# Second expert weights held in SBUF and addressed by TensorE through a register, instead of streamed beside the first weights

## The edit

`wring` holds the first weights alone, 256 KB a slot, loaded straight from the input `w1`. All second weights are loaded once into `w2_s` in SBUF, 16 KB of each partition, while `wring` shrinks by 8 KB of each partition. `wcat` is gone. A slot of the ring is free again after the up products of its block, no longer after the down products. For each block TensorE reads the expert's number from `eb` into a register and addresses the four pieces of the second weights through it.

```diff
-        wring = sb("wring", [P, WR, 2, FF])
+        wring = sb("wring", [P, WR, FF])
+        w2_s = sb("w2_s", [P, E * FC, P])
...
-        wcat = nc.dram_tensor("wcat", [E, P, 2 * FF], F32).ap()
...
-                    sp.wait_ge(*run_pe.at(f"dn{at}", before))
+                    sp.wait_ge(*run_pe.at(f"up{at}", before))
                 e = sp.value_load(eb[ly][0:1, RUNS[r][1], b:b + 1], min_val=0, max_val=E - 1)
-                sp.dma_start(wring[:, n % WR].rearrange("p a f -> p (a f)"),
-                             wcat[bass.ds(e, 1)].rearrange("o p f -> p (o f)")).then_inc(w_ring[n % WR], 16)
+                sp.dma_start(wring[:, n % WR], w1[bass.ds(e, 1)].rearrange("o p f -> p (o f)")).then_inc(w_ring[n % WR], 16)
...
             for e in range(E):
-                sp.dma_start(wcat[e][:, 0:FF], w1[e]).then_inc(w_cat, 16)
-                sp.dma_start(wcat[e][:, FF:2 * FF].rearrange("f (k d) -> f k d", k=FC),
-                             w2[e].rearrange("(k f) d -> f k d", f=P)).then_inc(w_cat, 16)
+                sp.dma_start(w2_s[:, e * FC:(e + 1) * FC], w2[e].rearrange("(k f) d -> f k d", f=P)).then_inc(w_cat, 16)
...
-            sp.wait_ge(w_cat, 16 * 2 * E)
...
-                    last = pe.matmul(hb[b % 2][:, f], wring[:, n % WR, 0, f], xT[:, b % 2], start=True, stop=True)
+                    last = pe.matmul(hb[b % 2][:, f], wring[:, n % WR, f], xT[:, b % 2], start=True, stop=True)
...
             def block_down(r, b):
 
-                n = FIRST[r] + b
+                ly, g = RUNS[r]
+                if b == 0:
+                    pe.wait_ge(*route_dve[ly].at("eb", g))
+                    if r == 0:
+                        pe.wait_ge(w_cat, 16 * E)
+                e = pe.value_load(eb[ly][0:1, g, b:b + 1], min_val=0, max_val=E - 1)
                 pe.wait_ge(*run_act.at(f"h{b}", r))
                 for k in range(FC):
                     f = slice(k * P, (k + 1) * P)
-                    last = pe.matmul(hb[b % 2][:, 0:P], hid[:, b % 2, f], wring[:, n % WR, 1, f], start=(k == 0), stop=(k == FC - 1))
+                    w = w2_s[:, bass.ds(e * FC + k, 1)].rearrange("p o d -> p (o d)")
+                    last = pe.matmul(hb[b % 2][:, 0:P], hid[:, b % 2, f], w, start=(k == 0), stop=(k == FC - 1))
```

## The computation

```python
gate_logits = x @ gate_w
top_vals, top_idx = jax.lax.top_k(gate_logits, TOP_K)
top_w = jax.nn.softmax(top_vals.astype(jnp.float32), axis=1)
combine = jnp.einsum('tke,tk->te', jax.nn.one_hot(top_idx, NUM_EXPERTS), top_w)
h = jax.nn.relu(jnp.einsum('td,edf->etf', x, w1))
expert_out = jnp.einsum('etf,efd->etd', h, w2)
final = jnp.einsum('etd,te->td', expert_out, combine)
...
x = x + attn(layernorm(x))
x = x + ffn(layernorm(x))
x = x + scan(layernorm(x))
x = x + ffn(layernorm(x))
```

## Where the time went without the edit

| what | value |
|---|---|
| time, median of 3 runs | 1338.59 us (1332.65 to 1342.34) |
| the profiled execution | 1335.95 us, span 1334.2 us |
| TensorE busy | 1083.2 us, 81% |
| VectorE, ScalarE, GpSimd busy | 64%, 54%, 41% |
| mean granted TensorE clock | 0.829 |
| moved by DMA | 155.86 MB, mean 117 GB/s |
| up products (L1432) | 1528 of 128x128, 212.2 us busy |
| down products (L1441) | 1528 of 128x128, 194.9 us busy |
| ring load | 191 of 512.0 KB, 4.5 us from issue to landing |

### Profiler output for the unedited kernel

The page is one execution under the profiler, slowest core; times in us unless marked ns, Lnnn a source line. Parts: engine busy times, 40 slices in busy tenths (PEclk is TensorE's granted clock), DMA queues, the critical chain, the costliest instruction groups (busy, mean ns, idle before and its releaser), DMA issues. The chain is left out here.

```text
span 1334.2 us, 19769 instructions
## 1 busy us (share of the span) xinstructions
PE 1083.2 (81%) x5797; PEld 808.1 (61%) x5797; DVE 851.4 (64%) x2958; ACT 723.0 (54%) x2042; POOL 540.9 (41%) x584
## 2 busy tenths in 40 slices
PE   3778789978989869898984879879899899796682
PEld 2445468746666534466752557757777687585672
DVE  3656766676887887698778666556556566653421
ACT  3777677677777857587664434434444445341120
POOL 3200220035354456644346856233453464552512
PEclk9555569965999975699887789989999899898986
DMA  9100236423333120233312145354453663565872
GB/s 265 52 0 1 79 93 182 127 65 98 105 117 110 32 67 25 66 107 115 107 34 75 32 140 176 110 158 141 129 167 99 202 205 120 156 199 172 251 219 75
DMA packets 105707, 155.86 MB, mean 117 GB/s; under 512 B 10016, under 2 KB 75680, under 8 KB 105472
## 3 DMA queue, kind: packets, MB, share of 16 engines
q1 hardware_dynamic: 92720, 134.31, 33.1%
q0 software_dynamic: 8528, 18.19, 4.7%
q10 hardware_dynamic: 4352, 2.10, 0.5%
HBM read 129.52 MB, written 29.23 MB: 119 GB/s over the span
## 5 line engine op out<-in xcount | busy, mean ns | idle before, releaser
L598 POOL TENSOR_TENSOR rings<-Rs_b,Abc 128x512 f32<-128x512 f32 x128 | 163.4, 1279 | 336.3 <-DVE Pw L996 334.6
L812 ACT ACTIVATE hid<-h_bank 128x512 f32<-128x512 f32 x191 | 113.3, 598 | 294.5 <-PE h_bank L1432 294.2
L740 ACT ACTIVATE sc_bank<-sc_bank,nmx_b 128x256 f32<-128x256 f32 x512 | 228.1, 448 | 60.9 <-DVE nmx_b L941 60.2
L1346 PE MATMUL sc_bank<-Pw,upto 128*128 128x512 f32 x256 | 159.6, 709 | 94.0 <-DVE Pw L996 93.6
L1432 PE MATMUL h_bank<-xT,wring 128*128 128x128 f32 x1528 | 212.2, 295 | 12.2 <-DVE xT L1124 9.7
L1432 PEld LDWEIGHTS h_bank<-xT,wring 128*128 128x128 f32 x1528 | 194.5, 206 | 26.6 <-DVE xT L1124 19.8
L941 DVE TENSOR_REDUCE nmx_b<-sc_bank 128x2 f32<-128x512 f32 x256 | 172.8, 683 | 54.6 <-PE sc_bank L1287 53.2
L1441 PE MATMUL h_bank<-wring,hid 128*128 128x128 f32 x1528 | 194.9, 281 | 3.0 <-ACT hid L812 2.9
L1441 PEld LDWEIGHTS h_bank<-wring,hid 128*128 128x128 f32 x1528 | 183.6, 195 | 6.2 <-ACT hid L812 4.5
L1133 DVE COPY eos<-h_bank 128x128 f32<-128x128 f32 x191 | 53.9, 288 | 199.5 <-PE h_bank L1441 199.0
L662 POOL DMA_INDIRECT gbuf<-yg,pos x128 | 124.6, 974 | 132.4 <-DMA yg<-eos 64.4
(11 more groups left out here) (173 smaller groups left out, 1485.9 us busy)
## 6 DMA issues: line engine op xcount, KB each, us to landing
wring<-wcat SPq DMA_DIRECT2D x191, 512.0 KB, 4.5
stage<-xg SPq DMA_DIRECT2D x41, 256.0 KB, 5.6
yg<-eos SPq DMA_DIRECT2D x41, 256.0 KB, 5.4
wcat<-in_w SPq DMA_DIRECT2D x16, 256.0 KB, 5.3
X<-in_x SPq DMA_DIRECT2D x16, 128.0 KB, 5.3
xg<-xnb,pos POOLq DMA_INDIRECT x128
gbuf<-yg,pos POOLq DMA_INDIRECT x128, 4.1
out<-X ACTq DMA_DIRECT2D x16, 128.0 KB
```

The lines of the kernel that those rows point to most:

```text
L598: pool.tensor_tensor(exp_slot(k).rearrange("p (n d) -> p n d", d=D), Rs[:, c].unsqueeze(1).broadcast_to([P, 4, D]), Abc[:, s].rearrange("p ...
L740: last = act.activation(s[:, c * L:(c + 1) * L], s[:, c * L:(c + 1) * L], ACT.Exp, bias=nmx_b[:, b % 2, c, r:r + 1], accum_out=Z_b[:, b % ...
L812: act.activation(hid[:, b % 2], hb[b % 2][:], ACT.Relu).then_inc(*run_act.done(f"h{b}", r))
L1346: last = pe.matmul(sc[2 + k % 2][:], w[:], v, start=(m == 0), stop=(m == len(products) - 1))
```

## Timing with the edit

The edit cost 0.6% of the run time.

With the change the kernel takes 0.6% longer: ratio 1.006 to the kernel before, 95% interval 1.0042 to 1.0077 (medians 1343.6 and 1336.12 us, 27 runs each). That is about 8 us lost, where 3 to 5 us gained were forecast. The profiled execution took 1340.36 us, span 1338.6 us.

The account below looks back on a forecast made before the run. The prediction took TensorE to bound the kernel from 800 us on, with transfers also holding it up at the end. 1338.6 - 11 (smaller transfers) + 6 (register work) = 1333.6; it predicted 1333 us, range 1314 to 1369.

Parts of the forecast that it names:

- The bound: From 800 us on, TensorE limits the kernel, busy for 434 of 534 us; at the end transfers hold it up too.
- The exposed register work: TensorE's register loads and address settings: 0.05 us exposed for each of 118 late blocks, little before, 6 us lost.
- The sum for all blocks: Register work on TensorE's sequencer over all 191 blocks, hidden or not: 134 us.
- The price of the work: One block's register load and four addresses on TensorE, estimated from SyncE's load start to transfer issue: 0.71 us.
- The cover: Most register work passes under down products already handed to TensorE; the sixteen of a pair of blocks take 2.0 us.
- The gain of the smaller transfers: Half the bytes of 191 ring loads (512 KB become 256 KB): 11 us gained in all.
- The ring waits: TensorE's waits for the ring of weights from 1200 us on, 2.0 us: all counted as gained.
- the two late refills of the stage: Staged rows after 1200 us land earlier with 1 MB less at 210 GB/s: 4 us gained each.
- less contention: Smaller transfers disturb others less elsewhere in the kernel: 1 us gained.
- The initial copy through DRAM: Early copy of the weights, dropped by the change; its place on the path not shown, so nothing counted.
- The rival: Sequencer has no lead after its waits; half of 0.71 us shows per late block, 42 us, about 1369 us; slower by over 1%: 0.30.

## Afterwards

### Why the prediction was wrong

The main cause of the loss: between the two down blocks of a pair, TensorE's sequencer (the part of the engine that decodes and issues its instructions) sets four addresses and loads the next block's register, 1.1 us or more in a row, while the products of one block cover only 0.9 to 1.0 us. So the engine stands idle there: 11.0 us in all for 0.2 before. With both loads of a pair moved ahead of the wait for the first block's hidden rows (ScalarE's output, which the down products multiply), these gaps were gone and the kernel was 0.8% faster than with the change as it stands. The prediction said 3 to 5 us faster; measured was 0.6% slower, 8 us of 1336 (interval 0.42% to 0.77%). The clock is not the cause: the mean granted in the profiled execution was 0.841, for 0.829 before.

- **The bound was named rightly.** TensorE was called the limit of the late part. Doing each register load twice made the kernel 55 us longer for 52 us more idle time ahead of its down products.
- **The exposed register work was sized wrongly: the step that failed.** The prediction priced a block's register work at 0.71 us, as SyncE does it, and let it pass under the sixteen queued products of a pair, 2.0 us; it left 0.05 us a block, 6 us in all. Measured is about 16 us: with all register work left out, every down product taking the second weights of expert 0 at a fixed address, the kernel is 0.59% faster than before, and with it 0.6% slower. (The sum for all blocks, 134 us, should read 191 x 0.71 = 136 us; nothing hangs on it.)
  - The price of the work was too low: the load and its check take 301 + 151 + 18 ns and with the pauses between them 0.58 us (1166.26 to 1166.84 in one pair), and the four addresses stretch the issue of a block from next to nothing to 0.53 us. In sum 1.1 us.
  - The cover was wrong. The second load of a pair can't start under the up products, because the wait for the first block's hidden rows stands before it. Only the eight products of that first block lie over it, 0.9 to 1.0 us. The rest shows: a median gap of 0.18 us ahead of 91 blocks, 11.0 us in all. After such a gap the products are also slower to get going: the eight of a block span 0.878 us from first to last start, for 0.782 in the kernel before. Ahead of the other 100 blocks the idle time grew from 6.6 to 10.3 us.
  - Neither part costs much alone. With a register load for every block and fixed addresses the kernel took 0.9953 of the time before; with a load for every block, and only the first of its four products addressed by the register, it took 0.9937; the gap in the pair was gone in both. With nothing but the two loads of a pair moved ahead of the wait for the first block's hidden rows, and all four addresses kept, that gap was gone as well and the ratio went from 1.006 to 0.9982: some 10 of the 16 us back. What stayed was idle time ahead of the other 100 blocks, 91 of them the first of a pair: 15.9 us for 6.6 before the change.
- **The gain of the smaller transfers had the right sign and was sized too high.** Counted were 11 us, measured 7.9 us, with all register work left out. The ring waits went from 2.0 us to none, as counted. For the two late refills of the stage 8 us were counted, from 1 MB less at 210 GB/s; the waits fell by 3.7 us without the register work (20.9 to 17.2 us). The byte rate was the wrong measure: of the 10.7 us from the first ring load's issue to the stage's landing, 3.8 us are SyncE issuing four loads one after the other, with a register load for each, and halving their bytes leaves that as it is. Only the landing behind them fell, from 6.93 to 5.14 us. Of the 7.9 us, 5.7 are these two kinds of waits; where the other 2 us come from, 1 us of them counted as less contention, no run shows. The initial copy through DRAM, for which nothing was counted, gives nothing to see: the first down product starts 192.8 us into the kernel, for 192.5 before.
- **The rival was the right one.** It was named as the strongest way to a slower kernel that the sequencer has no lead after its waits. Its price was too high, 42 us: it took half of the work to show in each late block, where about 0.2 us shows in about every second block, and 0.1 us for the slower start behind it.

The profile before held the warning. In a pair there, one block's hidden rows are ready at 1157.97 us, the last up products run until 1158.23, and the down products follow from 1158.07 on without a gap; anything put behind that wait has only the products of one block, 944 in 119.88 us or about 1.0 us for eight, to hide under. A sum of 0.71 us was set against the products of two blocks.

The page "Perfetto Trace Analysis" of the Trainium skill, in its section on Tensor Engine instructions, has a product or weight load that waits pushed to a wait queue, with the sequencer then free for the next instruction. By that rule the loads with fixed addresses could have run ahead of the wait for the hidden rows. This case's trace doesn't agree: with a fixed address, where the wait sits on a weight load, the next block's register load never started sooner than 0.069 us after ScalarE had finished the hidden rows of the block before it. The measurement decides.

### What to carry to other kernels

Register work on TensorE cost here what stuck out of its cover, the products that run meanwhile, and the cover began at the last wait ahead of it, not with the products queued before that wait. To price such a change, list the sequencer's row (load, check, one computation for each address) from the wait on, and set it against the engine's work issued after the same wait. Load registers ahead of a wait at which the sequencer would stand anyway; here that gave back about 10 us with not one instruction less. When transfers shrink, split the time to landing into issuing and moving before you scale it by the bytes.

### What the runs showed that was not expected

- Costs on the sequencer don't add. With the transfers of the change, loads alone add about 0.1% (0.9953 against 0.9941 without register work, intervals overlapping), a load with one address nothing that shows (0.9937), and both parts in full 1.2%.
- The sequencer runs far ahead when nothing holds it: in the kernel with a fixed address, the register load for a block started up to 2.5 us before the first weight load for the down products of the block ahead of it. It is a semaphore wait that ends the lead, and even one that sits on a weight load does.
- A product addressed by a register is no slower than one at a fixed address (both 0.275 us in the median), and the compiled kernel reuses computed addresses while the register stays the same: 36 computations in place of 764 when it was loaded once a run, at 0.9919 of before.
